# Which gathers of a graph kernel SyncE fetches row by row, and when

## The chip, the cores and the metric

One core of one Trainium2 chip runs the whole kernel. The metric is the device time of one execution in microseconds (us); the median of 3 runs of the kernel before is 1058.31 us (1056.51 to 1058.53). Engines: TensorE (PE), VectorE (DVE), ScalarE (ACT), GpSimd (POOL), SyncE (SP).

## The reference, cut to what matters

A graph of 6250 nodes with 128 channels has 106250 edges, sorted by target node.

```
ef       = relu(edge_attr @ We1 + be1) @ We2 + be2
ef       = ef * sigmoid(edge_weight[:, None] @ Wt + bt)
combined = concatenate([x[src], ef], axis=1)
msg      = relu(combined @ Wn1 + bn1) @ Wn2 + bn2
agg      = segment_sum(msg, dst, num_segments=6250)
out      = layernorm(x + (agg + x))
```

`x[src]` is a gather: 106250 rows of 128 floats. The first half of `combined @ Wn1` does not depend on the edge, so the kernel multiplies all nodes by that half once (a node table in DRAM, bias included) and gathers rows of the table.

## The kernel before, in words

**Tiling.** Edges are taken in pairs of groups: a group is 512 edges (4 tiles of 128, one edge a partition), a pair is 1024 edges. There are 104 pairs (PAIRS), numbered 0 to 103. Each pair needs 8 gathers of 128 rows. The first 4 pairs gather rows of x itself before the node table exists; pairs 4 to 103 gather from the table.

**Gathers on POOL.** `gather_rows` (L518) issues one indirect DMA for one tile, from the loop at L527. The buffer `gathered` has room for 4 pairs (BODY). Before its gathers, pair p waits for `pre_ready`, a count that DVE raises when it has added the gathered rows of a pair to the product (L1124, called "the add of pair p" below). Up to pair 19, pair p waits for the add of pair p-4, whose place it takes; from pair 20 (CLOSE_FROM) it waits for the add of pair p-2 (L529).

**Fetched tiles.** In some pairs (FETCHED) POOL leaves out the eighth gather (L536), and SP brings those 128 rows instead: `fetch_rows` (L474) loads the row numbers into registers (L485, one load instruction for all rows of the call) and issues one small DMA for each row (L489). One tile is spread over several passes of SP's loop; at most FETCH_ROWS rows belong to one pass. The rows land in `fetched`, which has two places. `place_rows` (L581) on ACT waits until all 128 rows are in and copies them to their place in `gathered`.

**The steps.** PE, ACT and DVE run through the same steps s = 0, 1, ..., with the work on pair p spread over several steps. In step s PE transposes the edge attributes of pair s (L822), adds up pair s-3 (L804), multiplies pair s-2 by the second half of Wn1 (L845), makes the first layer of pair s (L858) and the second layer of pair s-1 (L870). ACT applies relu to pair s-3 (L590), copies the transposed attributes of pair s to SBUF (eaT, L624), and makes the sigmoid of pair s (tw, L647). DVE does the add of pair s-2 (L1124) and makes efw of pair s-1 (L1145). PE's first layer of pair s waits for ACT's copy of step s, and everything later on PE waits behind it. When 512 nodes have got all of their edges, they are finished inside a few steps: staged by ACT (L683), multiplied by PE (L789), normalised by DVE and scaled by ACT.

**SP's loop.** Pass n (n = 4 to 103, L493) waits until PE has transposed pair n-4, loads the edge attributes of pair n, waits until ACT has made tw of pair n-4, loads the edge weights of pair n (512 KB, one number broadcast to 128 partitions), and then calls `fetch_rows(n)`. SP does this in order, one instruction after the other, with no more than this on its queue until the last store.

Of the kernel before, what the change touches and what calls it, by code (L numbers as in the profile page):

```python
# [76 lines left out]
CLOSE_FROM = 20  # L77


FETCH_ROWS, FETCH_STEPS = 11, 12  # L80
FETCHED = list(range(13, 98, FETCH_STEPS))


def gnn_kernel(nc, x, src, dst, edge_attr, edge_weight, We1, be1, We2, be2, Wt, bt, Wn1, bn1, Wn2, bn2, out):
# [6 lines left out]
    BODY = 4  # L91
# [20 lines left out]
    with ExitStack() as ctx:  # L112
# [6 lines left out]
        def sem(name):  # L119
# [108 lines left out]
        eaT_ps, eaT_ready, h1_ps, h1_ready, tw_ready = (  # L228
            sem(n) for n in ("eaT_ps", "eaT_ready", "h1_ps", "h1_ready", "tw_ready"))
# [178 lines left out]
        @block.sync  # L408
        def _(sp):
            def load_x(c):  # L410
                sp.dma_start(x_sb[:, c * XCH:(c + 1) * XCH, :],
                             x_blocks[:, c * XCH:(c + 1) * XCH, :]).then_inc(x_in[c], 16)

            def load_rows(tile, a, landed):
                last, first, second = by_group(a)
                for to, of in ((tile[0:SG, 0, :], last), (tile[SG:P, 0, :], first), (tile[0:ROWS[1], 1, :], second)):
                    sp.dma_start(to, of).then_inc(landed, 16)

            def edges_of(n):

                return (E - SE if n < 2 else (n // 2 - 1) * SE) + n % 2 * PE2

            def load_edges(n):
                sp.dma_start(ea[n // 2 % 2][:, n % 2 * PAIR:(n % 2 + 1) * PAIR, :],
                             edge_attr[bass.ds(edges_of(n), PE2), :].rearrange("(g p j) f -> p g (j f)", p=P, j=TILES))\
                    .then_inc(ea_in[n % BODY], 16)

            def load_weights_of(n):

                sp.dma_start(ew[n // 2 % 2][:, n % 2 * PAIR:(n % 2 + 1) * PAIR, :].rearrange("p g e -> p (g e)"),  # L430
                             edge_weight[bass.ds(edges_of(n), PE2)].rearrange("(a e) -> a e", a=1).to_broadcast([P, PE2]))\
                    .then_inc(ew_in[n % BODY], 16)

            def load_raw_e(n, a, b):

                part = src[E - SE:E] if a < SG else src[0:SE]
                sp.dma_start(raw_e[:, a:b, :], part.rearrange("(g p j) -> p g j", p=P, j=TILES)
                             [:, a % SG:(b - 1) % SG + 1, :]).then_inc(raw_e_in[n], 16)

            load_raw_e(0, 0, 2)  # L440
            for c in range(CHUNKS):
                load_x(c)
                if c == 1:
                    load_raw_e(1, 2, 4)
                if c == 3:
                    load_raw_e(2, 4, 8)
                    load_rows(src_rows, src, src_in)
            sp.dma_start(x_sb[0:LAST, FULL, 0:C], x_last).then_inc(x_in[CHUNKS], 16)
            load_rows(dst_rows, dst, dst_in)
            for to, of in loads_sp:  # L450
                sp.dma_start(to, of).then_inc(weights_in, 16)

            for b, (rows, n) in enumerate(BLOCKS):
                sp.wait_ge(table_ready, b + 1)
                sp.dma_start(table_blocks[:, b, :] if b < FULL else table_last,
                             table_sb[b][0:rows, 0:n * C]).then_inc(table_out[min(b // RING, 2)], 16)
                if b == RING:
                    load_edges(0)
                    load_edges(1)
            load_weights_of(0)  # L460
            load_weights_of(1)
            sp.wait_ge(span_ready, 2)
            for r in range(2):
                sp.dma_start(spans_dram[r * P:r * P + ROWS[r], :], span_i[0:ROWS[r], r, :]).then_inc(span_out, 16)
            load_edges(2)
            load_edges(3)
            sp.wait_ge(span_out, 32)
            sp.dma_start(spans[:, :, :], spans_dram.rearrange("(a g) k -> a g k", a=1)).then_inc(spans_in, 16)
            for to, of in loads_late:
                sp.dma_start(to, of).then_inc(late_in, 16)  # L470
            load_weights_of(2)
            load_weights_of(3)

            def fetch_rows(n):  # L474

                f, at = divmod(n - (FETCHED[0] - FETCH_STEPS + 3), FETCH_STEPS)
                if not 0 <= f < len(FETCHED) or at * FETCH_ROWS >= P:
                    return
                if f == 0 and at == 0:
                    wait_table(sp)  # L480
                if at == 0 and f > 1:
                    sp.wait_ge(placed, f - 1)
                g = FETCHED[f] * PAIR + PAIR - 1
                parts = range(at * FETCH_ROWS, min((at + 1) * FETCH_ROWS, P))
                rows = nc.values_load_multi_w_load_instructions(  # L485
                    src_rows[g % P:g % P + 1, g // P, :].rearrange("a (p j) -> a j p", j=TILES)
                    [:, ORDER[TILES - 1], parts.start:parts.stop], engines=(SP_ENGINE,), min_val=0, max_val=N - 1,
                    skip_runtime_bounds_check_because="the edge's source node, which the inputs bound")[1]
                for part, row in zip(parts, rows):  # L489
                    sp.dma_start(fetched[part:part + 1, f % 2, :], table[bass.ds(row, 1), :])\  # L490
                        .then_inc(rows_in[f % 2], 16)

            for n in range(BODY, PAIRS):  # L493
                sp.wait_ge(eaT_ps, n - BODY + 1)
                load_edges(n)
                sp.wait_ge(tw_ready, n - BODY + 1)
                load_weights_of(n)
                if n == BODY:
                    sp.wait_ge(src_in, 48)
                fetch_rows(n)  # L500
            sp.wait_ge(last.y_done, 1)
            sp.dma_start(out_last, x_sb[0:LAST, FULL, 0:C]).then_inc(y_out, 16)

# [2 lines left out]
        def _(pool):  # L506
# [20 lines left out]
            for p in range(RAW // PAIR, PAIRS):  # L527
# [6 lines left out]
                for q in range(PAIR):  # L534
                    for t in range(TILES):
                        if p in FETCHED and q * TILES + t == PAIR * TILES - 1:  # L536
                            continue
# [10 lines left out]
        def _(act):  # L548
# [32 lines left out]
            def place_rows(p):  # L581

                f = FETCHED.index(p)
                act.wait_ge(rows_in[f % 2], (f // 2 + 1) * (16 * P))
                act.wait_ge(pre_ready, p - (BODY - 1))
                nc.scalar.activation(gathered[:, p % BODY * PAIR + PAIR - 1, (TILES - 1) * C:TILES * C],
                                     fetched[:, f % 2, :], ACT.Copy).then_inc(placed, 1)
# [17 lines left out]
            def step(i, k):  # L605
                s = i * BODY + k
                if s >= PAIRS + 2:
                    if s == PAIRS + 2:
                        last_step((PAIRS - 1) % BODY * PAIR)
                    return  # L610
                if live(i, k, ADD_LAG):
                    copy_sums(s - ADD_LAG, k - ADD_LAG)
                if TILE < k <= TILE + BT // 2 and 1 <= i < TURNS:
                    finish_one(act, blocks, low["now"], lambda b: copy_tiles((k - TILE - 1) * 2), False)
                if live(i, k, H_LAG):
                    g = s - H_LAG
                    at = g % BODY * PAIR
                    act.wait_ge(pre_ready, g + 1)
                    relu(h[:, at:at + PAIR, :].rearrange("p q e -> p (q e)")).then_inc(h_ready, 1)
                if s in FETCHED:  # L620
                    place_rows(s)
                if live(i, k, 0):
                    act.wait_ge(eaT_ps, s + 1)
                    nc.scalar.activation(eaT[:, k % 2, :], psT[:, :], ACT.Copy).then_inc(eaT_ready, 1)  # L624
                if s < RAW - RAW_BEFORE - 1:
                    copy_raw(s)
                if s == 0:
                    act.wait_ge(table_out[0], 16 * RING)
                    relu_h1(s)
                if s == 1:  # L630
                    act.wait_ge(table_out[1], 16 * RING)
                if live(i, k, 0):
                    if s < BODY:
                        for n in ([], [0], [1], [2, 3])[s]:
                            weigh(n)
                    else:
                        weigh(s)
                    if s:
                        relu_h1(s)
                if s == RAW - RAW_BEFORE - 2:  # L640
                    copy_raw(s + 1)
# [812 lines left out]
```

## Time and profile before

| | us |
|---|---|
| median of 3 runs | 1058.31 |
| profiled execution, its own time | 1060.79 |
| its span, first to last instruction | 1059.0 |
| POOL busy | 782.3 (74%) |
| PE busy | 865.2 (82%) |
| DVE busy | 649.5 (61%) |
| ACT busy | 590.3 (56%) |
| SP: DMAs issued for fetched rows | 1024 |
| POOL: gathers from the table | 792 |

How to read it: "busy" counts the time in which an engine works; an engine can set the pace while its busy share is below another's, because the time between two of its instructions is not counted. The chain of waits follows the last instruction back to what released it. In the timeline, the bracket at the end of a row gives the idle time just before it and what ended that. A "q" behind an engine's name means its sequencer, which issues DMAs and loads registers. PEclk is the clock granted to TensorE as a share of full speed.

### The profile page before, as it was taken

To read this page: it belongs to the slowest core of one execution; us is meant where nothing else is said; L and a number is where in the kernel's file an instruction comes from. 1 tells how busy PE (TensorE), PEld (TensorE's weight loads), DVE (VectorE), ACT (ScalarE), POOL (GpSimd) and SP (SyncE) were. 2 spreads that over 40 slices of the span, in tenths; PEclk is the share of its full clock that TensorE was granted. 3 is DMA by queue.
4 is the path that set the end of the run, shared out by engine and by line. 5 is a ranking of instruction groups with operands and counts; after the bars stand their busy time and mean duration, and the time that the engine had idled before them with its cause. 6 is when DMAs were issued, how large, how long until landed. Compare 5 with 4: busy or idle time off the path is not lost.

```text
span 1059.0 us, 18862 instructions
## 1 busy us (share of the span) xinstructions
PE 865.2 (82%) x5031; PEld 636.0 (60%) x5032; DVE 649.5 (61%) x1688; ACT 590.3 (56%) x657; POOL 782.3 (74%) x833
## 2 busy tenths in 40 slices
PE   6999959988877788787787887888788787787884
PEld 6667636666655566555666665656666565564663
DVE  4767736766664664674556655656556566557566
ACT  5576626665565565564554654655555554555542
POOL 7777777577777777777777777777777777777773
PEclk9999969999999989999898998998899999999897
DMA  8944454445444444454444445444434445444221
GB/s 240 296 147 141 143 172 145 129 152 173 136 132 143 123 143 143 123 153 136 128 128 151 143 120 150 133 134 143 139 118 152 125 133 153 126 141 144 82 52 52
DMA packets 80573, 148.66 MB, mean 140 GB/s; under 512 B 20071, under 2 KB 48934, under 8 KB 80454
## 3 DMA queue, kind: packets, MB, share of 16 engines
q1 hardware_dynamic: 51494, 89.79, 25.5%
q0 software_dynamic: 26368, 54.05, 20.1%
q10 hardware_dynamic: 2592, 3.48, 0.9%
q8 instruction: 45, 0.74, 0.3%
q14 instruction: 74, 0.61, 0.2%
HBM read 140.85 MB, written 6.40 MB: 139 GB/s over the span
## 4 chain that ended last, share of the span: by engine, by line
POOL 45%; issue 21%; PE 15%; DMA 8%; DVE 7%; SPq 2%; ACT 2%; DVEq 1%; ACTq 0%; POOLq 0%
POOL gathered L518 45%; DMA gathered<-node_table,src_e 6%; PE psS L804 4%; PE psM L845 3%; PE psE L870 3%; DVE h L1124 2%; PE psH L858 2%; DMA x_sb<-in_x 1%; SPq L490 1%; ACT h L590 1%; DVE onehot L1130 1%; SPq L485 1%; PE psT L822 1%; ACT tw L647 0%; PE psS L789 0%
## 5 line engine op out<-in xcount | busy, mean ns | idle before, releaser
L518 POOL DMA_INDIRECT gathered<-node_table,src_e x792 | 750.4, 947 | 250.7 <-issue 234.4
L804 PE MATMUL psS<-onehot,h 128*128 128x128 f32 x1656 | 241.7, 306 | 94.7 <-ACT h L590 93.1
L655 ACT ACTIVATE h<-psH,be_c 128x1024 f32<-128x1024 f32 x104 | 115.8, 1113 | 317.4 <-PE psH L858 317.2
L804 PEld LDWEIGHTS psS<-onehot,h 128*128 128x128 f32 x1656 | 223.5, 216 | 112.9 <-issue 58.9
L1124 DVE TENSOR_TENSOR h<-psM,gathered 128x1024 f32<-128x1024 f32 (+1 forms) x104 | 122.8, 1182 | 248.6 <-DMA gathered<-node_table,src_e 211.0
L647 ACT ACTIVATE tw<-ew,bt_c,wt_c 128x1024 f32<-128x1024 f32 x104 | 235.3, 2263 | 14.8 <-DVE efw L1145 14.5
L845 PE MATMUL psM<-wn,efw 128*128 128x128 f32 x1664 | 214.7, 285 | 4.8 <-DVE h L1124 4.8
L870 PE MATMUL psE<-h,we 128*128 128x512 f32 x416 | 212.3, 634 | 0.0
L845 PEld LDWEIGHTS psM<-wn,efw 128*128 128x128 f32 x1664 | 207.9, 203 | 5.6 <-DVE h L1124 5.6
L1145 DVE SCALAR_TENSOR_TENSOR efw<-psE,be_c,tw 128x1024 f32<-128x1024 f32 x104 | 133.2, 1280 | 102.6 <-PE psE L870 101.7
L1130 DVE TENSOR_SCALAR onehot<-split_ids,dst_e 128x65 f32<-128x65 f32 x832 | 174.0, 272 | 0.0
L870 PEld LDWEIGHTS psE<-h,we 128*128 128x128 f32 x416 | 72.7, 195 | 131.6 <-issue 131.6
L858 PE MATMUL psH<-eaT,we 64*128 64x512 f32 x416 | 120.5, 656 | 33.9 <-DMA gathered<-node_table,src_e 20.8
L590 ACT ACTIVATE h<-h 128x1024 f32<-128x1024 f32 (+1 forms) x108 | 110.6, 1026 | 65.1 <-DVE h L1124 64.6
L1138 DVE TENSOR_REDUCE found<-onehot 128x128 f32<-128x512 f32 x104 | 109.8, 1055 | 3.6
L822 PEld LDWEIGHTS psT<-ident,ea 128*128 128x128 f32 x416 | 52.5, 142 | 54.1 <-issue 54.1
L1088 DVE TENSOR_TENSOR acc<-acc,found 128x128 f32 x204 | 58.1, 285 | 21.3 <-issue 17.2
L624 ACT ACTIVATE eaT<-psT 128x512 f32<-128x512 f32 x104 | 61.3, 589 | 12.9 <-PE psT L822 10.4
L822 PE MATMUL psT<-ident,ea 128*128 128x128 f32 x416 | 62.9, 274 | 0.0
L858 PEld LDWEIGHTS psH<-eaT,we 64*128 64x128 f32 x416 | 32.0, 188 | 48.4 <-DMA gathered<-node_table,src_e 26.5
L789 PE MATMUL psS<-wn,staged_own 128*128 128x128 f32 x88 | 21.4, 329 | 36.7 <-ACT h L590 36.7
L789 PEld LDWEIGHTS psS<-wn,staged_own 128*128 128x128 f32 x88 | 15.3, 218 | 41.5 <-issue 41.5
(112 smaller groups left out, 340.6 us busy)
## 6 DMA issues: line engine op xcount, KB each, us to landing
ew<-in_edge_weight SPq DMA_DIRECT2D x104, 512.0 KB
ea<-in_edge_attr SPq DMA_DIRECT2D x104, 256.0 KB, 2.9
fetched<-node_table SPq DMA_DIRECT2D x1024, 0.5 KB
gathered<-node_table,src_e POOLq DMA_INDIRECT x792, 2.5
x_sb<-in_x SPq DMA_DIRECT2D x6, 512.0 KB, 9.4
out_y<-x_sb ACTq DMA_DIRECT2D x12, 256.0 KB
node_table<-gathered SPq DMA_DIRECT2D x7, 256.0 KB, 5.4
node_table<-h SPq DMA_DIRECT2D x4, 256.0 KB, 3.8
```

The lines of the kernel that those rows point to most:

```text
L518: pool.indirect_dma_start(to, None, rows, bass.IndirectOffsetOnAxis(index, 0)).then_inc(landed, by)
L590: return nc.scalar.activation(at, at, ACT.Relu)
L647: nc.scalar.activation(tw[:, s % 2, :].rearrange("c (o i m) -> c o i m", o=2, i=2), ew[s // 2 % 2][:, s % 2 * PAIR:(s % 2 + 1) * PAIR, :] ...
L655: nc.scalar.activation(h1[:, s % 2, :], psH[:, :, :].rearrange("p r e -> p (r e)"), ACT.Relu, bias=be1_c[:, :]).then_inc(h1_ready, 1)
L804: return nc.tensor.matmul(to, h[:, (k - SUM_LAG) % BODY * PAIR + q, t * C:(t + 1) * C], hot, start=(t == 0), stop=(t == TILES - 1))
L822: mm = nc.tensor.transpose(psT[:, (a * PAIR + q) * P:(a * PAIR + q + 1) * P], ea[k // 2][:, k % 2 * PAIR + q, a * P:(a + 1) * P], ident[:, :])
L845: mm = nc.tensor.matmul(psM[:, q, t * P:(t + 1) * P], efw[:, (k - MSG_LAG) % 2, of], wn1[:, 1, :], start=True, stop=True)
L858: mm = nc.tensor.matmul(psH[:, a, :], we1[a * F:(a + 1) * F, :], eaT[a * F:(a + 1) * F, k % 2, :], start=True, stop=True)
L870: mm = nc.tensor.matmul(psE[:, r, :], we2[:, :], h1[:, (k - EF_LAG) % 2, r * GE:(r + 1) * GE], start=True, stop=True)
L1124: return nc.vector.tensor_tensor(to, of, rows, ALU.add)
L1130: made = nc.vector.tensor_scalar(onehot[:, (k - MSG_LAG) % 2, q * TILES + t, :].rearrange("p (a b) -> p a b", b=IDS), split_ids[:, :, 0:ID ...
L1145: nc.vector.scalar_tensor_tensor(efw[:, (k - EF_LAG) % 2, :], psE[:, :, :].rearrange("p r e -> p (r e)"), be2_c[:, :], tw[:, (k - EF_LAG) ...
```

## The change

Three edits.

- FETCHED goes from 8 pairs (13, 25, ..., 97) to 9 pairs (17, 27, ..., 97). A pass issues up to 13 rows instead of 11, so a tile takes 10 passes (nine of 13 rows and one of 11) instead of 12 (eleven of 11 and one of 7). The first pass of the first tile is n = 11 instead of n = 4, and the last pass of the tile of pair p is n = p+3 instead of p+2.
- In SP's pass, `fetch_rows(n)` stands ahead of the wait for tw and of the load of the edge weights, instead of behind them.
- ACT copies the fetched rows of pair p in step p+1 instead of step p, that is, one step ahead of the step in which DVE adds them.

```diff
-FETCH_ROWS, FETCH_STEPS = 11, 12
-FETCHED = list(range(13, 98, FETCH_STEPS))
+FETCH_ROWS, FETCH_STEPS = 13, 10
+FETCHED = list(range(17, 98, FETCH_STEPS))
...
-                f, at = divmod(n - (FETCHED[0] - FETCH_STEPS + 3), FETCH_STEPS)
+                f, at = divmod(n - (FETCHED[0] - FETCH_STEPS + 4), FETCH_STEPS)
...
             for n in range(BODY, PAIRS):
                 sp.wait_ge(eaT_ps, n - BODY + 1)
                 load_edges(n)
-                sp.wait_ge(tw_ready, n - BODY + 1)
-                load_weights_of(n)
                 if n == BODY:
                     sp.wait_ge(src_in, 48)
                 fetch_rows(n)
+                sp.wait_ge(tw_ready, n - BODY + 1)
+                load_weights_of(n)
...
-                if s in FETCHED:
-                    place_rows(s)
+                if s - 1 in FETCHED:
+                    place_rows(s - 1)
```

## Rows read from the trace of the kernel before

**Rows 1.** The page: the chain that ended last, and POOL's group of gathers.
```profile
POOL 45%; issue 21%; PE 15%; DMA 8%; DVE 7%; SPq 2%; ACT 2%; DVEq 1%; ACTq 0%; POOLq 0%
...
L518 POOL DMA_INDIRECT gathered<-node_table,src_e x792 | 750.4, 947 | 250.7 <-issue 234.4
```
**Rows 2.** Waits, whole span: us in total, times, longest us.
```profile
POOL gathered L518 <- issue: 234.4, 768, 0.6
...
POOL gathered L518 <- DVE h L1124: 16.3, 24, 8.0
ACT gathered L586 <- DMA fetched<-node_table: 16.0, 1, 16.0
```
**Rows 3.** Timeline of POOL: start, duration, instruction [idle before, releaser].
```profile
84.96 0.94 POOL L518 DMA_INDIRECT gathered<-node_table,src_e  x1 [1.52 <-DVE h L1124]
...
202.41 0.94 POOL L518 DMA_INDIRECT gathered<-node_table,src_e  x1 [0.30 <-issue]
211.37 0.94 POOL L518 DMA_INDIRECT gathered<-node_table,src_e  x1 [8.01 <-DVE h L1124]
...
221.67 0.94 POOL L518 DMA_INDIRECT gathered<-node_table,src_e  x1 [0.62 <-issue]
...
1043.55 0.96 POOL L518 DMA_INDIRECT gathered<-node_table,src_e  x1 [0.30 <-issue]
```
**Rows 4.** Timeline of ACT: the first copy of fetched rows.
```profile
146.65 0.31 ACT L586 ACTIVATE gathered<-fetched 128x128 f32<-128x128 f32 x1 [16.02 <-DMA fetched<-node_table]
```
**Rows 5.** Timeline of DVE: adds of pairs 12, 13, 17, 18 and 19.
```profile
157.82 1.23 DVE L1124 TENSOR_TENSOR h<-psM,gathered 128x1024 f32<-128x1024 f32 x1
165.05 1.23 DVE L1124 TENSOR_TENSOR h<-psM,gathered 128x1024 f32<-128x1024 f32 x1
...
200.58 1.23 DVE L1124 TENSOR_TENSOR h<-psM,gathered 128x1024 f32<-128x1024 f32 x1 [0.24 <-PE psM L845]
209.38 1.22 DVE L1124 TENSOR_TENSOR h<-psM,gathered 128x1024 f32<-128x1024 f32 x1
219.69 1.22 DVE L1124 TENSOR_TENSOR h<-psM,gathered 128x1024 f32<-128x1024 f32 x1
```
**Rows 6.** Timeline of SP's queue: passes 4, 8, 13, 14 and 15.
```profile
49.74 4.91 SPq L490 DMA_DIRECT2D fetched<-node_table  x11
...
79.21 0.41 SPq L424 DMA_DIRECT2D ea<-in_edge_attr  x1
79.67 1.70 SPq L430 DMA_DIRECT2D ew<-in_edge_weight  x1
...
127.02 4.44 SPq L490 DMA_DIRECT2D fetched<-node_table  x11
131.51 0.41 SPq L424 DMA_DIRECT2D ea<-in_edge_attr  x1
...
135.18 4.43 SPq L490 DMA_DIRECT2D fetched<-node_table  x11
...
142.51 3.16 SPq L490 DMA_DIRECT2D fetched<-node_table  x7
```
**Rows 7.** The chain in order of time: start, duration, what.
```profile
132.47 2.53 SPq L485
140.62 1.72 SPq L485
145.45 1.17 DMA fetched<-node_table
```
**Rows 8.** Timeline of PE: transposes of pair 7.
```profile
85.73 0.60 PE L822 MATMUL psT<-ident,ea 128*128 128x128 f32 x4
```
**Rows 9.** Busy time by stretch: stretch, length, busy us of each engine, granted clock.
```profile
147.00:155.00 8.00, 7.42 (x21) 3.77 (x22) 1.59 (x3) 5.51 (x7) 5.87 (x8) 0.56 0.43 146
155.00:163.00 8.00, 8.00 (x53) 5.90 (x53) 6.10 (x18) 5.72 (x6) 6.17 (x7) 1.00 0.49 155
```
**Rows 10.** Waits of SP's own queue: us in total, times, longest us.
```profile
SPq L430 <- ACT tw L647: 149.4, 73, 4.9
...
SPq L424 <- PE psT L822: 20.5, 14, 4.9
```

## The prediction

> **What bounds the kernel now.** I read the page's chain first. Two thirds of it are POOL's gathers and the pauses between them [rows 1]: 792 gathers of 947 ns, behind nearly each of them a pause of 0.3 us that nothing ended but the engine itself (234.4 us in 768 pauses, [rows 2]). So POOL is taken up all the time at about 1.25 us a gather, though the page calls it 74% busy. Next I read the waits, for the time in which POOL did not issue: 16.3 us behind DVE's add, in 24 waits, the longest 8.0 [rows 2]. POOL's timeline shows that this is one real stall. At 211.37 the first gather of pair 20 starts after 8.01 us of idleness, where 0.30 is usual; there are 1.52 at pair 8 and 0.62 at pair 21; the other waits are no longer than the usual pause [rows 3]. From 211.37 to the last gather at 1043.55 there are 665 gathers, 664 intervals in 832.2 us, 1.253 each, so nothing else has held POOL up. What is behind the last gather (1059.0 - 1043.55 = 15.4 us) is a tail that this change does not touch. The end of the kernel is therefore the start of pair 20, plus 1.253 us for each gather, plus the tail.
>
> Why is pair 20 late? It is the first that waits for the add of pair p-2, and the add of pair 18 ends only at 209.38 + 1.22 = 210.60 [rows 5]; 0.77 later POOL starts. ACT's one long wait tells why the adds are late: at 146.65 ACT copies the first fetched tile (pair 13, in step 13) after 16.02 us of waiting for its rows [rows 2, 4]. SP's timeline gives the reason: its passes 4 to 15 carry the rows, ten of them take 135.18 - 49.74 = 85.4 us, 8.54 each [rows 6], while a step of PE there takes about 7.2 (165.05 - 157.82, [rows 5]). SP falls behind from the first pass, and the last of the rows lands at 145.45 + 1.17 = 146.62 [rows 7]. No later copy waits: that wait occurs once [rows 2].
>
> **The change part by part.** *One gather fewer.* 791 instead of 792, at 1.253: -1.25 us. Pairs 4 to 19 lose one gather before and after (pair 13, now pair 17), so pair 20's own time is the same 211.37 - (8.01 - 0.30) = 203.66 if nothing holds it; the gather less comes behind it.
>
> *The wait at step 13 goes.* What is late next? The new first tile is copied in step 18, and its rows start with pass 11, which waits for the transposes of pair 7: 85.73 + 0.60 = 86.33 [rows 8]. Price of a pass of 13 rows: a pass of 11 costs 8.54 on average, 8.16 at its cleanest (135.18 - 127.02); the average holds such things as the 1.70 us issue of edge weights at 79.67, else 0.46 [rows 6]. Two more rows cost two issues of 4.44/11 = 0.40 and two more numbers to load, (2.53 - 1.72)/4 = 0.20 each [rows 6, 7]: 1.2 together. So 9.8 us, at the cleanest 9.4. SP finds its other waits met in this stretch (PE is ahead of it), so passes 11 to 19 take 9 x 9.77 = 87.9, and pass 20 starts at 174.3. Its 11 rows are out 7.6 later (131.51 to 135.18 + 4.43 = 8.1, less 0.5 for the weights, which now come behind) and landed 146.62 - 145.67 = 0.95 after that [rows 6, 7]: at 182.8. ACT comes there at about 171 (an estimate: pair 15's last gather starts at 84.96 + 63 x 1.25 = 163.7 [rows 3], with landing, add and relu behind it), so ACT still waits, some 12 us. The wait is moved, not removed.
>
> What it costs is read from the old wait, by adds. After the copy at 146.65 the add of pair 12 ended 12.4 us later (157.82 + 1.23) and that of pair 13 19.6 later [rows 4, 5]. PE ran there at the low level of its clock (0.56 of full in the 8 us behind the wait, about 1.2 GHz, 1.00 after it, [rows 9]); before it had stood still for over 10 us, and I take the same here. A copy in step s thus gives the add of pair s in 19.6 us; for s = 18 that is pair 18, and 1.6 more, since a block of nodes is finished there (209.38 - 200.58 = 8.8 between two adds instead of 7.2, [rows 5]). With 0.77 to POOL's start: 182.8 + 22.0 = 204.8, against 203.66: a stall of 1.1. The add of pair 19 comes 10.3 later (219.69 - 209.38), 0.3 more than POOL's ten: 1.4 together. Before it was 7.71 + 0.32 = 8.03. Gain 6.6.
>
> *From both sides.* With clean passes of 9.4 the rows land at 179.5 and nothing stalls: the full 8.0 is won. If a blocked issue like the one at 79.67 (1.24 more than 0.46) comes in one pass of four on top, a pass costs 10.1, the rows land at 185.8 and the stall is 4.4. I take 9.77, since it is the average of ten real passes.
>
> *Later tiles.* SP goes straight on: the second tile lands at 182.8 + 0.5 + 9 x 9.6 + 8.5 = 278, and pair 29, which waits for the add of pair 27, starts at 203.66 + 1.4 + 9 x 10.02 - 1.25 = 294.0; the add's end and 0.77 are 278 + 13.2 = 291.2. Covered, by 3 us. From there SP needs about 10 x 9.6 - 1.2 = 95 us a tile, POOL 79 x 1.253 = 99, so the cover grows by 4 a tile, to the 10 us or so at which SP waits for PE.
>
> *Rows ahead of the tw wait.* Before, SP stood 149.4 us in 73 waits for tw and 20.5 for transposes [rows 10], time in which it could have issued rows. 128 more rows cost 128 x 0.61 = 78 us of SP, which fits there. The weights of a pair now leave a pass later than they could, 9 us or so, but four steps ahead of their use; at its worst (passes 15 and 16, whose weights leave at some 135 and 145) ACT wants them near 144 and 154 (by the gathers of pairs 12 and 13, estimated as above). I cost this edit at nothing; without that cover it would be up to 3 us once, in a stretch in which POOL is ahead anyway. *The copy a step later:* 0.3 us of ACT [rows 4] nine times, on an engine that waits elsewhere: nothing.
>
> A row's DMA lands 1.17 us after its issue [rows 7]. [...]
>
> The sum: -1.25 - 6.6 = -7.85. The profiled execution took 1060.79 (span 1059.0), 2.5 more than the median, and would come to 1052.9; for the median, 1058.31 - 7.85 = 1050.5.
>
> **The rivals.** *The stall stays at pair 20.* If the first tile lands at 189.4 or later, the stall is the old one and only the gather is won: 1058.31 - 1.25 = 1057.1. For it: one pass needs 9.3% more than I priced, (189.4 - 182.8)/9 = 0.7 us, and the old pass with the 1.70 us issue comes to 9.4, where the cleanest has 8.16. Against it: ten of them average out. Chance 0.13.
>
> *SP becomes the bound (the other side).* From 10 x w - 1.2 = 99, passes of w = 10.0 us, each tile is later than POOL wants it, and every copy holds ACT, PE and, through the add of pair p-2, POOL. At 10.0 the first tile lands at 184.9, the ninth 8 x 98.8 later at 975.3, and the add of pair 97 is there for POOL at 988.5; POOL would want it for pair 99 at 203.66 + 79 x 10.02 - 8 x 1.25 = 985.2, so it is 3.3 late. The 90 passes add 0.9 for each 0.01 of w: at 10.07 the whole gain of 9.3 is gone, at 10.2 it is 21 us late: 1058.3 - 9.3 + 21 = 1070. For it: SP would issue or load in 9.6 of 9.9 us. Against: the waits of rows 10 show 170 us to spare, and 78 are wanted. Chance 0.07. The Trainium skill counts a kernel as DMA-bound when the issuing sequencer's track is solid with DMA slices, and asks for large descriptors ("Perfetto Trace Analysis", What "DMA-bound" means), which speaks against more rows of 512 B; here the track has gaps.
>
> *No low clock behind the new wait.* Then the adds come about 2.8 us earlier, no stall is left and the time is 1058.3 - 8.0 - 1.25 = 1049.0; this lies within the forecast.
>
> **How the numbers follow.** Forecast 0.80 (with 1049.0 to 1053.5 from the bounds, and 1 us on each side for the spread of the runs: 1048 to 1054.5), stall stays 0.13, SP bound 0.07. Less than 0.2% (2.1 us) is no change that can be measured. Faster: the forecast and a little of the second, 0.82; same: the rest of the second and a little of the third, 0.12; slower 0.06. The range leaves out the third case and reaches to the second: 1047.5 to 1057.0.
>
> **What would show it.** Right: POOL's first gather of pair 20 at 203.7 to 206, and no other idle time over 1 us behind it; one wait of ACT's copy, of 8 to 14 us, ending near 183, perhaps a second of some 8 us near 278; SP's passes 9.4 to 9.8 apart from 86.3 on; 791 gathers. Wrong: pair 20 at 211 or later; SP's track without waits up to the end and copies that wait in each tile; or a gather interval other than 1.25 us.

## The result, and the profile after

The changed kernel takes 1053.24 us in the median of 8 runs (1051.14 to 1055.33) against 1057.84 for the kernel before in runs beside it. The ratio of the runs is 0.9951, 95% interval 0.9937 to 0.9965: 5.2 us or 0.5% faster (3.7 to 6.7); the two medians differ by 4.6. In a second set of runs the same kernel has 0.9954 (0.9941 to 0.9967), 4.9 us. The profiled executions differ by more: 1060.79 before, 1052.93 after, 7.9 us. Where these 3 us lie is the main question of what follows.

First the page and the waits of POOL and ACT, of the changed kernel (they answer to [rows 1, 2]).

```profile
span 1051.1 us, 19241 instructions
...
POOL 52%; issue 24%; PE 8%; DMA 7%; DVE 4%; ACT 2%; SPq 1%; ACTq 0%; DVEq 0%; POOLq 0%
...
L518 POOL DMA_INDIRECT gathered<-node_table,src_e x791 | 749.8, 948 | 242.5 <-issue 236.6
```

```profile
POOL gathered L518 <- issue: 236.6, 776, 0.3
...
ACT gathered L586 <- DMA fetched<-node_table: 14.6, 2, 9.0
...
POOL gathered L518 <- DVE h L1124: 6.0, 15, 1.7
...
ACT tw L647 <- DMA ew<-in_edge_weight: 1.2, 1, 1.2
```

One gather is gone, POOL and its own pauses have 76% of the chain instead of 66%, and the longest wait for an add is 1.7 us instead of 8.0. POOL's timeline (start, duration, instruction, idle time before it) shows what is left: the wait at pair 8, and none at pair 20, which starts at 204.31, or at pair 21.

```profile
85.22 0.94 POOL L518 DMA_INDIRECT gathered<-node_table,src_e  x1 [1.69 <-DVE h L1124]
...
204.31 0.94 POOL L518 DMA_INDIRECT gathered<-node_table,src_e  x1 [0.30 <-issue]
...
214.30 0.94 POOL L518 DMA_INDIRECT gathered<-node_table,src_e  x1 [0.30 <-issue]
...
1034.96 0.94 POOL L518 DMA_INDIRECT gathered<-node_table,src_e  x1 [0.30 <-issue]
```

SP's queue at the first tile, passes 11 and 20 (compare [rows 6]); the two copies on ACT that waited; DVE's adds of pairs 17, 18 and 19.

```profile
86.62 0.38 SPq L424 DMA_DIRECT2D ea<-in_edge_attr  x1
90.17 5.66 SPq L490 DMA_DIRECT2D fetched<-node_table  x13
95.88 0.37 SPq L430 DMA_DIRECT2D ew<-in_edge_weight  x1
...
171.75 0.42 SPq L424 DMA_DIRECT2D ea<-in_edge_attr  x1
174.84 4.79 SPq L490 DMA_DIRECT2D fetched<-node_table  x11
```

```profile
180.65 0.31 ACT L586 ACTIVATE gathered<-fetched 128x128 f32<-128x128 f32 x1 [9.01 <-DMA fetched<-node_table]
...
274.63 0.31 ACT L586 ACTIVATE gathered<-fetched 128x128 f32<-128x128 f32 x1 [5.54 <-DMA fetched<-node_table]
```

```profile
191.00 1.21 DVE L1124 TENSOR_TENSOR h<-psM,gathered 128x1024 f32<-128x1024 f32 x1
199.63 1.20 DVE L1124 TENSOR_TENSOR h<-psM,gathered 128x1024 f32<-128x1024 f32 x1
209.92 1.22 DVE L1124 TENSOR_TENSOR h<-psM,gathered 128x1024 f32<-128x1024 f32 x1
```

Nine passes take 171.75 - 86.62 = 85.1, 9.46 each. The copy still waits, 9.0 us, but the add of pair 18 ends at 200.83, 20.2 behind the copy and 3.5 ahead of pair 20.

### The profile page after: what moved, and what is told of

The parts are those of the page before. It is cut to its first block, busy times and chain, and to the rows that moved or that the text cites. A ratio compares the mean times of both kernels' runs of the same rounds, so it can differ in the third digit from the quotient of the medians.

```text
span 1051.1 us, 19241 instructions
## 1 busy us (share of the span) xinstructions
PE 851.2 (81%) x5031; PEld 616.9 (59%) x5032; DVE 650.9 (62%) x1688; ACT 592.4 (56%) x658; POOL 781.9 (74%) x832
## 4 chain that ended last, share of the span: by engine, by line
POOL 52%; issue 24%; PE 8%; DMA 7%; DVE 4%; ACT 2%; SPq 1%; ACTq 0%; DVEq 0%; POOLq 0%
POOL gathered L518 52%; DMA gathered<-node_table,src_e 5%; PE psS L804 3%; PE psM L845 2%; DVE h L1124 2%; DMA x_sb<-in_x 1%; PE psH L858 1%; DMA spans_dram<-span_i 1%; ACT h L590 1%; PE psE L870 1%; ACT x_sb L668 0%; DVE onehot L1130 0%; ACT tw L647 0%; ACT staged_own L683 0%; SPq L417 0%
## 5 line engine op out<-in xcount | busy, mean ns | idle before, releaser
L804 PE MATMUL psS<-onehot,h 128*128 128x128 f32 x1656 | 228.9, 295 | 63.4 <-ACT h L590 60.2
L804 PEld LDWEIGHTS psS<-onehot,h 128*128 128x128 f32 x1656 | 211.7, 206 | 81.7 <-issue 48.0
L870 PE MATMUL psE<-h,we 128*128 128x512 f32 x416 | 214.6, 640 | 0.0
L845 PE MATMUL psM<-wn,efw 128*128 128x128 f32 x1664 | 207.9, 279 | 4.8 <-DVE h L1124 4.8
L845 PEld LDWEIGHTS psM<-wn,efw 128*128 128x128 f32 x1664 | 199.9, 197 | 5.6 <-DVE h L1124 5.6
L858 PE MATMUL psH<-eaT,we 64*128 64x512 f32 x416 | 122.9, 668 | 74.3 <-DMA gathered<-node_table,src_e 66.7
L624 ACT ACTIVATE eaT<-psT 128x512 f32<-128x512 f32 x104 | 61.6, 592 | 10.9 <-PE psT L822 7.6
```

What stands on the lines that cost most here:

```text
L804: return nc.tensor.matmul(to, h[:, (k - SUM_LAG) % BODY * PAIR + q, t * C:(t + 1) * C], hot, start=(t == 0), stop=(t == TILES - 1))
L845: mm = nc.tensor.matmul(psM[:, q, t * P:(t + 1) * P], efw[:, (k - MSG_LAG) % 2, of], wn1[:, 1, :], start=True, stop=True)
L858: mm = nc.tensor.matmul(psH[:, a, :], we1[a * F:(a + 1) * F, :], eaT[a * F:(a + 1) * F, k % 2, :], start=True, stop=True)
L870: mm = nc.tensor.matmul(psE[:, r, :], we2[:, :], h1[:, (k - EF_LAG) % 2, r * GE:(r + 1) * GE], start=True, stop=True)
```

## The experiments

All ratios are against the kernel before in runs on the same chip; the experiments ran on three chips. A difference in us given with a ratio is worked out from that ratio. This table holds, for the profiled execution of each kernel, what the timelines of POOL and ACT show: the start of pair 8; the first copy and its wait; the start of pair 20 and its idle time over the usual 0.30; the last gather; the span.

| profiled execution | pair 8 | first copy (wait) | pair 20 (stall) | last gather | span |
|---|---|---|---|---|---|
| before | 84.96 | 146.65 (16.0) | 211.37 (7.7) | 1043.55 | 1059.0 |
| before_again | 87.40 | 145.33 (12.0) | 208.19 (2.0) | 1039.53 | 1055.7 |
| before_close28 | 87.22 | 145.3 (12.3) | 205.86 (0) | 1037.48 | 1053.1 |
| before_drop_first | 85.64 | none early | 205.57 (0) | 1038.28 | 1054.5 |
| before_late_start | 86.51 | 144.5 (12.2) | 206.92 (1.1) | 1040.17 | 1056.3 |
| after | 85.22 | 180.65 (9.0) | 204.31 (0) | 1034.96 | 1051.1 |
| after_again | 85.81 | 181.9 (9.8) | 204.43 (0) | 1035.46 | 1051.6 |
| after_close32 | 86.60 | 181.8 (8.7) | 205.20 (0) | 1036.22 | 1051.7 |
| after_late_start | 87.60 | 183.4 (9.4) | 206.32 (0) | 1035.80 | 1051.9 |
| after_copy_at_p | 84.87 | 180.0 (17.7) | 210.03 (6.5) | 1039.59 | 1056.3 |
| after_weights_first | 86.17 | 185.0 (10.9) | 206.33 (1.0) | 1039.03 | 1054.5 |

**The kernel before in a second execution (before_again).** No edit.

> The kernel before, unchanged, with a second profile. Theory (the stall of 8.0 us at pair 20 was larger in the profiled execution than in most, because SP's first ten passes held two blocked issues of edge weights of 1.2 us each): time 1057.8 +- 1, the wait of ACT's first copy 11 to 15 us instead of 16.0, POOL's stall at pair 20 4 to 7 us instead of 8.0. Rival (the stall is the same in each execution, and the 3 us between the first profile and the median of the runs are the tail or the pace of the gathers): stall 8.0 again, the copy's wait 16 again, and the difference stands behind pair 20.

Measured: 0.9999 (0.9987 to 1.001) and in profile a stall of 2.0 us, even less than expected. The rows for POOL and for ACT's first copy in this second execution of the kernel before:

```profile
87.40 0.94 POOL L518 DMA_INDIRECT gathered<-node_table,src_e  x1 [4.01 <-DVE h L1124]
...
208.19 0.94 POOL L518 DMA_INDIRECT gathered<-node_table,src_e  x1 [2.27 <-DVE h L1124]
218.50 0.94 POOL L518 DMA_INDIRECT gathered<-node_table,src_e  x1 [0.64 <-issue]
```

```profile
145.33 0.31 ACT L586 ACTIVATE gathered<-fetched 128x128 f32<-128x128 f32 x1 [12.05 <-DMA fetched<-node_table]
```

Two things moved, and the theory had only one of them. SP's rows were in 1.3 us earlier, and the adds behind them recovered 1.8 us faster (62.9 from the copy to pair 20, against 64.7): together pair 20 is 3.2 us earlier. And POOL itself came 2.4 us later, since pair 8 had waited 4.01 us instead of 1.52 [rows 3]. A stall is the difference of two arrivals; here both had shifted. The rival is out: pair 20 makes up 3.2 of the 3.3 us between the two profiled executions, and behind it the gathers run at 1.252 us here and 1.253 there.

**The stall without the change (before_close28).**

```diff
-CLOSE_FROM = 20
+CLOSE_FROM = 28
```

> The kernel before with CLOSE_FROM = 28 instead of 20, so that pair 20 no longer waits for the add of pair 18; SP's rows and the 16 us wait of ACT's copy are as before. Theory (the late first tile costs only through POOL's wait at pair 20): the copy's wait stays at 11 to 16 us, POOL has no stall there, and the time falls by the stall that the runs have, 5 to 8 us, to 1050 to 1053. Rival (what was won comes from the pace of PE or from SP): no gain, 1057.8.

Measured: 0.9958 (0.9941 to 0.9975), 4.4 us. The copy still waits 12.3 us and SP's rows are as before, yet no stall is left. So the late first tile costs through pair 20's wait, and that wait is worth some 4.4 us in these runs, a little less than the 5 to 8 expected. It also says that, within the intervals, this one constant wins as much in the kernel before as the three edits of the change together.

**Without the first tile (before_drop_first).**

```diff
-FETCHED = list(range(13, 98, FETCH_STEPS))
+FETCHED = list(range(25, 98, FETCH_STEPS))
```

> The kernel before without its first fetched tile (pair 13): 7 fetched tiles, 793 gathers, passes of 11 rows as before from pair 25 on. Theory: the copy's wait and the stall at pair 20 go, one gather more is issued (+1.25): -4 to -7 us, 1051 to 1054. Rival (a fetched tile is worth more than its gather, or the stall is not from that tile): within 2 us of before.

Measured: 0.9967 (0.9958 to 0.9977), 3.5 us, with one gather more. With 1.25 for that, the stall is worth 4.7 us. In the kernel before, the first of the eight fetched tiles thus cost more than the gather that it saved.

**The copy back in step p (after_copy_at_p).**

```diff
-                if s - 1 in FETCHED:
-                    place_rows(s - 1)
+                if s in FETCHED:
+                    place_rows(s)
```

> The changed kernel with the copy put back to step p (the first in step 17); rows, passes and order as changed. Theory (the step later is what covers the first tile): the first rows land at the same 180 to 183, so the copy waits some 19 us instead of 9; the add of pair 18 comes some 6 us too late for pair 20, and one or two of the next tiles wait without cost: 5 to 7 us slower than the changed kernel, 1057 to 1060, about as before. Rival (the step does not matter, PE makes up for it): 1053.

Measured: 1.001 (0.9996 to 1.0024): the whole gain is gone. The rows are in at the same time, the copy waits 17.7 instead of 9.0, and the stall is back, as expected.

```profile
POOL gathered L518 <- issue: 235.4, 771, 0.6
ACT gathered L586 <- DMA fetched<-node_table: 28.7, 5, 17.7
...
POOL gathered L518 <- DVE h L1124: 13.8, 20, 6.8
```

**The order of rows and weights (after_weights_first).**

```diff
                 load_edges(n)
+                sp.wait_ge(tw_ready, n - BODY + 1)
+                load_weights_of(n)
...
                 fetch_rows(n)
-                sp.wait_ge(tw_ready, n - BODY + 1)
-                load_weights_of(n)
```

> The changed kernel with the order in SP's pass put back: wait for tw and load of the edge weights first, then the rows. Theory (SP waits 78 us in all even with the extra rows, and the order only moves a wait): the first rows land 0.5 us later, no stall at pair 20, time 1053.2 +- 1, same as changed. Rival (with 13 rows a pass SP has no time for the wait for tw, some 3 us in a pass): passes of 11 to 12 us, copies that wait in most tiles, 1056 or more.

Measured: 0.9974 (0.9961 to 0.9986), by the ratios some 2 us slower than the changed kernel's 0.9951 and 0.9954. The second of those comes from another chip, and the intervals just touch. The theory had said no difference and no stall, and the profile speaks against it; the rival had the sign, not the mechanism, for the passes stay short. SP's queue in passes 11 and 20 of this kernel:

```profile
87.58 0.38 SPq L424 DMA_DIRECT2D ea<-in_edge_attr  x1
90.83 0.33 SPq L430 DMA_DIRECT2D ew<-in_edge_weight  x1
94.35 5.66 SPq L490 DMA_DIRECT2D fetched<-node_table  x13
...
175.34 0.41 SPq L424 DMA_DIRECT2D ea<-in_edge_attr  x1
175.80 0.46 SPq L430 DMA_DIRECT2D ew<-in_edge_weight  x1
178.93 4.79 SPq L490 DMA_DIRECT2D fetched<-node_table  x11
```

The rows of pass 11 begin 6.8 us behind its edge load, against 3.6 (90.17 - 86.62) after the change: pass 11 still has SP on time, so it does wait for tw, and these 3.2 us stay with the passes of the first tile. The rows end 4.1 us later (0.9 of it from a later start, 86.17 against 85.22 at pair 8), the copy is at 185.0 and a stall of 1.0 us is back. That stall is what the profile shows for the order; behind pair 20 this execution loses another 2.0 us (832.70 against 830.65 to the last gather), whose cause is open.

**A late start in both kernels (before_late_start, after_late_start).** Zeros are written where zeros are, ahead of step 0 of ACT.

```diff
+LATE = 8
...
+            for n in range(LATE):
+                act.wait_ge(tables_zero, 1 + len(BLOCKS) + n)
+                zero_counts(0)
             act.wait_ge(weights_in, 16 * N_WEIGHTS)
...
-            dve.wait_ge(tables_zero, 1 + len(BLOCKS))
+            dve.wait_ge(tables_zero, 1 + len(BLOCKS) + LATE)
```

> The kernel before with a late start: ACT writes eight more times zeros where zeros are, ahead of step 0 (0.6 us and a wait each, 5 to 6 us, of which 2.5 fall into ACT's idle time). Theory (a late start only delays pair 8, and pair 20 waits anyway for adds that hang on SP's rows, so the stall there takes the delay up): pair 8 starts 2.5 to 3.5 us later than the 85.0 to 87.4 of the two profiles so far, pair 20 still at 208 to 211.5, time within 1.5 us of before. Rival (a late start goes through to the end): +2.5 to +3.5 us.

> The changed kernel with the same eight extra writes of zeros ahead of step 0. Theory (with the stall at pair 20 gone, nothing takes a late start up): pair 8 and pair 20 both 2.5 to 3.5 us later than in the changed kernel, time 1055.5 to 1057, a gain over before of 1 to 2.5 us instead of 4.6. Rival (the start is off the path): 1053.2.

Measured: 0.9991 (0.9976 to 1.0006) for the kernel before, 0.9961 (0.9947 to 0.9975) for the changed one. The time of the first is as expected, but not its profile: pair 8 is no later than in before_again, and pair 20, at 206.92, is earlier than the 208 given. The second kept a gain of 4.1 us where 1 to 2.5 were expected, some 1 us less than the changed kernel has without the edit, with intervals that overlap. The profiles agree with the mechanism (pair 20 at 206.32 without a stall in the changed kernel, the stall down to 1.1 in the kernel before), but the start moves by as much of its own accord: pair 8 lies anywhere from 84.9 to 87.4 in the kernels without the edit, and at 86.5 and 87.6 with it. How far a late start goes through, the medians do not settle.

**The changed kernel again, and without the early wait (after_again, after_close32).** The second has CLOSE_FROM = 32.

> The changed kernel, unchanged, with a second profile. Theory (POOL's start of pair 20 is now set by the start of the kernel alone: pair 8's wait for the add of pair 4, which was 1.2 to 3.9 us over the usual pause in the profiles so far, plus a fixed run of gathers): no stall over 1 us at pair 20, pair 20 = pair 8 + 119.0 +- 0.3, span = pair 20 + 847 +- 1.5, time 1051 to 1055. Rival (the first fetched tile still holds pair 20 in part of the executions): a stall of 1 to 4 us at pair 20.

> The changed kernel with CLOSE_FROM = 32, so that the first two copies, which wait for rows, cannot hold POOL through the add of pair p-2. Theory (after the change nothing is left to win there): same as the changed kernel of these runs, within 1 us. Rival (a stall at pair 20 in part of the executions makes up the gap between the 7.9 us that the two profiles differ and the 4.6 of the medians): 2 to 3 us faster than the changed kernel, with less spread.

Measured: 0.9954 (0.9941 to 0.9967) and 0.9944 (0.9931 to 0.9958), 0.8 us apart in the medians and 1.1 by the ratios, within the intervals. Neither has a stall at pair 20, and after has none either; the five runs of after_close32 spread no less (2.1 us) than those of after_again (1.1). Nothing supports the rival, though the intervals are too wide to exclude its 2 us by the times alone. Pair 20 is 118.6 to 119.1 behind pair 8 in these two and in after, at its least a little under the 118.7 given.

**More rows a pass (after_rows15).**

```diff
-FETCH_ROWS, FETCH_STEPS = 13, 10
+FETCH_ROWS, FETCH_STEPS = 15, 9
```

> The changed kernel with up to 15 rows a pass and 9 passes a tile (pairs 17, 26, ..., 89: nine tiles as well, 791 gathers), so that only the load on SP's passes changes. Theory (two more rows a pass are 1.2 us, a pass costs 10.7, and a tile takes 93 us of SP where POOL needs 71 gathers, 89 us): SP falls 4 us behind with each tile, the copies wait in all tiles or the weights come late, about 30 to 40 us slower than changed: 1083 to 1095. Rival (SP's issue is not what sets the pace): within 3 us of changed.

Measured: 1.0225 (1.0209 to 1.0242), 1082.45 us: 29 us slower than the changed kernel with the same number of gathers. The time is half a us under the expected range. SP is the bound here: its passes of 15 rows are mostly 10.5 to 10.9 us apart, and from 190 to 900 us it waits 5.6 us in all. All nine copies wait, and behind eight of them POOL waits over 1 us:

```profile
ACT gathered L586 <- DMA fetched<-node_table: 123.7, 9, 17.0
POOL gathered L518 <- DVE h L1124: 42.6, 27, 6.4
...
ACT tw L647 <- DMA ew<-in_edge_weight: 2.7, 3, 1.6
```

**Ten tiles (ten_tiles, ten_tiles_weights_first).** Rows from pass 4 on, without a pause.

```diff
-FETCHED = list(range(17, 98, FETCH_STEPS))
+FETCHED = list(range(13, 94, FETCH_STEPS)) + [102]
...
-                f, at = divmod(n - (FETCHED[0] - FETCH_STEPS + 4), FETCH_STEPS)
+                f, at = divmod(n - 4, FETCH_STEPS)
```

> The changed kernel with ten fetched tiles: pairs 13, 23, ..., 93 and 102, rows from pass 4 on without a pause, so 790 gathers. Theory (each gather that POOL leaves out is 1.25 us as long as no copy is late enough to hold pair p+2): the first copy (pair 13, step 14) waits to about 146, the stall at pair 20 does not come back because the copy is a step later than in the kernel before, time 1052.0, 1.25 less than changed. Rival (the late first tile brings the stall back): pair 20 at 206 or later, 1054 to 1057.

Measured: 1.0049 (1.0032 to 1.0065), slower than before and than either had expected. The stall at pair 20 is back, as the rival had it (211.40, 5.7 us), but not from a late copy: no copy waits at all. ACT waits for edge weights:

```profile
ACT tw L647 <- DMA ew<-in_edge_weight: 99.7, 34, 5.7
POOL gathered L518 <- DVE h L1124: 15.2, 16, 6.0
```

From pass 4 on SP needs over 9 us a pass where PE needs about 7.2 a step [rows 5], until its lead of four passes is used up; the weights of a pair, last in their pass, are then issued when ACT wants them (its first wait for them ends at 97.27). The second kernel puts the weights first and has CLOSE_FROM = 32.

> Ten fetched tiles from pass 4 on as in ten_tiles, but with the edge weights loaded ahead of the rows in SP's pass, and CLOSE_FROM = 32. Theory (ten_tiles was slow because ACT waited 99.7 us in 34 waits for edge weights issued at the end of late passes): weights come 9 us earlier, those waits fall below 15 us, pair 20 is not held, 790 gathers: 1 us faster than the changed kernel of these runs, 1051.5 to 1053. Rival (SP that is never idle is itself too slow, in whatever order): 1058 or more.

Measured: 0.995 (0.9936 to 0.9965), 1053.07 us. The two edits came together, so the run does not show what each wins. The waits for weights fall to 11.8 us, none over 1.7:

```profile
ACT tw L647 <- DMA ew<-in_edge_weight: 11.8, 17, 1.7
...
POOL gathered L518 <- DVE h L1124: 8.7, 19, 3.2
```

The gather less is seen in the profile: from pair 8 (86.98) to the last gather (1035.41) it takes 948.4, against 949.65 in after_again. In the time it is not seen: same as the changed kernel. No kernel tried here beats the changed one by more than the intervals.

## Why the prediction was right, and where its size was off

The forecast was 1050.5 us, 7.85 less, with a range from 1047.5 to 1057.0. The median of 1053.24 lies inside it, but the gain is 5.2 us by the ratio (3.7 to 6.7) and 4.6 by the medians. The mechanism held in each part that could be tested; one term was mis-sized.

*One gather fewer, 1.25 us.* Held: 791 gathers, still 1.253 us each behind pair 20 ((1034.96 - 204.31)/663).

*The wait at step 13 goes; what is late next is the copy in step 18, and it is covered.* Held, with more room than given. The passes took 9.46 where 9.77 was chosen (its terms, 8.54 + 1.2, make 9.74), nearer to the clean 9.4; the rows were in by 180.65 instead of 182.8, and from the copy to the end of the add of pair 18 it took 20.2 us instead of 21.2. The low clock behind the wait was there but cost less. Stretches that start 0.35 us behind the copy have a granted clock of 0.56 in the kernel before [rows 9] and of 0.68 in the changed one:

```profile
181.00:189.00 8.00, 7.41 (x30) 4.23 (x31) 2.19 (x7) 6.45 (x8) 5.86 (x8) 0.68 0.45 143
```

PE's timeline has the price, from its first layer behind the copy to its next sums (L804); first the kernel before, then the changed one.

```profile
147.58 2.08 PE L858 MATMUL psH<-eaT,we 64*128 64x512 f32 x4 [12.66 <-ACT eaT L624]
...
154.02 1.98 PE L804 MATMUL psS<-onehot,h 128*128 128x128 f32 x16
...
157.71 1.13 PE L858 MATMUL psH<-eaT,we 64*128 64x512 f32 x4
...
161.17 2.05 PE L804 MATMUL psS<-onehot,h 128*128 128x128 f32 x16
```

```profile
181.59 2.08 PE L858 MATMUL psH<-eaT,we 64*128 64x512 f32 x4 [4.90 <-ACT eaT L624]
...
187.05 1.95 PE L804 MATMUL psS<-onehot,h 128*128 128x128 f32 x16
...
190.72 1.13 PE L858 MATMUL psH<-eaT,we 64*128 64x512 f32 x4
...
194.17 2.05 PE L804 MATMUL psS<-onehot,h 128*128 128x128 f32 x16
```

In both kernels the same work takes about 3.5 us one step later, at full clock. Behind the copy it took 6.44 us before, 3.0 more, and 5.46 after, 2.0 more. PE had stood idle for 12.66 us before and for only 4.90 after, not for over 10 as the forecast had taken over from the old wait. The difference of 1.0 us is the 1.0 by which the add of pair 18 came sooner than forecast.

So no stall remained, where 1.4 us were forecast. That the two profiles differ by 7.86 us, and the forecast was 7.85, is in part a coincidence: 1.4 were won on that stall and lost again at pair 8 (0.3), on the tail (0.7) and in smaller pieces.

*The term that was mis-sized: "Before it was 7.71 + 0.32 = 8.03", and that this was carried over to the median.* The stall at pair 20 is 7.7 us in one execution and 2.0 in another of the same kernel. What the runs have is 4.4 (before_close28) to 4.7 us (before_drop_first). With 4.6 in place of 8.0, and none left after, the sum is -1.25 - 4.6 = -5.85. That lies inside the interval of the ratio (3.7 to 6.7 us) and 0.7 to 1.0 above the 5.2 and 4.9 us of the two sets of runs; this rest is within the noise, and its cause stays open. A sign for the mis-sized term was there beforehand: the profiled execution took 1060.79 where the three runs had at most 1058.53. The forecast noted the 2.5 us and then took them off both kernels alike. As far as two profiles of each kernel show, they belonged to that one execution of the kernel before: the second one took 1057.48, and the two of the changed kernel 1052.93 and 1053.50, all close to their medians. In that execution the first tile was later than in before_again and the recovery slower, both of which the change covers, while a late start, which the old stall hid, now goes to pair 20 (205.20 and 206.32 in after_close32 and after_late_start, whose pair 8 is late).

*Rows ahead of the tw wait, "at nothing".* As a cost, right: in the changed kernel ACT waited for edge weights once, for 1.2 us. What the edit wins was in the sum without being named, since the working let the rows of pass 11 follow its edge load at once. With the order put back they leave 3.2 us later behind that load, and the stall of 1.0 us in after_weights_first is what the profile shows of it. It was the expectation of that run, not the forecast, that missed this.

*The copy a step later, "0.3 us of ACT ... nothing".* As a cost, right; but it is the edit on which the gain hangs (after_copy_at_p: 1.001).

*Later tiles.* Right: the second copy waited (5.5 us, at 274.6; 278 was given) and held nothing, the others did not wait.

*The rivals.* "The stall stays" did not come about, but is what happens without the later copy. "SP becomes the bound" did not come about at 13 rows and did at 15, where a pass was worked out as 10.7 us, over the 10.0 from which it was to decide. At 13 rows little was left: from 190 to 900 us SP waits some 20 us in all. "No low clock behind the new wait" did not come about either; the 2.8 us given for it are near the 3.0 that the low clock cost before.

## What to carry to other kernels

A stall is the difference of two arrivals. Before its length is put into a sum, ask what moves each of them, and profile a second execution: the part that jitters is not won at its full size, and what the stall had hidden can come to light. When the profiled execution is slower than all timed runs, the excess may lie in the very wait that stands out, as it did here, so price the change for the median from the lower end. And a helper queue that is filled ever more turns into the bound abruptly: here two rows more a pass cost 29 us, with copies that waited for the rows in every tile, and rows issued too early starved the weights that stood behind them in the pass.

## What the runs showed of the hardware that was not expected

The start of the kernel moves by over 2 us between executions, and a drop of TensorE's clock goes with it. Two executions of the kernel before, the same stretch (the columns are those of [rows 9]): in the first the clock is at full, in before_again at 0.76 on average, with fewer matmuls done, and pair 8 starts at 84.96 and 87.40.

```profile
20.00:27.00 7.00, 6.37 (x57) 6.37 (x58) 2.82 (x5) 4.04 (x8) 5.45 (x6) 1.00 0.85 269
```

```profile
20.00:27.00 7.00, 5.54 (x35) 5.54 (x36) 2.28 (x5) 2.19 (x4) 5.38 (x6) 0.76 0.78 250
```

Some 0.8 us came earlier still: the transposes that wait for x in this stretch start at 21.46 in before_again and at 20.63 in the other.

All 14 profiled executions bear this out. In six of them the clock is at 1.00 (2.4 GHz) in every stretch from 10 to 90 us, and pair 8 starts at 84.87 to 85.81. In the other eight it falls for some us to 0.50 (1.2 GHz), which gives one stretch of 7 us a mean of 0.76, and pair 8 starts at 86.17 to 87.60. In six of these it is the stretch shown here, in before_late_start that from 34 to 41 us and in ten_tiles_weights_first that from 55 to 62. A late arrival of x is not needed for it: in after_weights_first and ten_tiles_weights_first those transposes start at 20.46 and 20.57, no later than in the six, and pair 8 is late all the same (86.17 and 86.98). Both kernels with the late start are among the eight, and their pair 8 (86.51 and 87.60) lies where the drop goes with it in the others (86.17 to 87.40) or 0.2 us behind, so their extra writes show no clear delay of their own. What makes the clock fall in one execution and not in another was not tested.
